# Routed experts of the second layer: three unequal parts, rows loaded six blocks ahead, pairs combined at the end by ScalarE and TensorE

### What is the reference?

```python
logits = xt @ gate_w.T
scores = softmax(logits)
idx = top_k(scores + gate_b, 2)[1]
weights = take_along_axis(scores, idx)
cw = sum(one_hot(idx, 8) * weights[..., None], axis=1)
h1 = einsum('td,efd->etf', xt, w1) + b1
h3 = einsum('td,efd->etf', xt, w3) + b3
y = einsum('etf,edf->etd', swiglu(h1 * h3), w2) + b2
routed = einsum('te,etd->td', cw, y)
shared = swiglu((xt @ sw1.T + sb1) * (xt @ sw3.T + sb3)) @ sw2.T + sb2
x = x + gb * (routed + shared)
```

### What does the change do?

The parts become 1,024, 2,048 and 1,024 tokens: 15 + 23 + 15 = 53 routed blocks instead of 46. The order becomes 8 shared blocks, the first part's 15, 2 shared, the other 38 routed, 6 shared. Five blocks' weights and six blocks' rows are asked for at the start, and then each loop asks for weights, stores a block and asks for rows six blocks ahead, with four row buffers. The counts of tokens before each token are summed by quarters. The routed blocks' biases are selected by TensorE and ScalarE, where VectorE did it. VectorE no longer combines inside the loop: after the last block ScalarE multiplies all 64 gathered rows by their weights, TensorE adds pairs in PSUM, with the experts' second bias for shared blocks whose sum was not seeded with it, and VectorE adds the sums.

```diff
-PARTS = 2
-PT = NT // PARTS
-RB = 2 * PT * P // SLOTS + NE1 - 1
-NROUTED = PARTS * RB
+QT = 8
+PART_QUARTERS = (1, 2, 1)
+PT = [QT * q for q in PART_QUARTERS]
+RB = [2 * t * P // SLOTS + NE1 - 1 for t in PT]
+NROUTED = R0[PARTS]
...
-    NW, NX, NY, NGOT = 5, 4, 4, 8
-    AFTER = NW
-    SHARED_FIRST, SELECT_AT, IN_LOOP, EVERY = 11, 4, 8, 2
-    ORDER = ([("shared", i) for i in range(SHARED_FIRST)] + [("routed", m) for m in range(NROUTED)]
-             + [("shared", i) for i in range(SHARED_FIRST, NSHARED)])
+    NW, NX, NY, NGOT = 5, 4, 4, 4
+    SHARED_FIRST, SHARED_THEN = 8, 2
+    SLOTS_AHEAD = NX + 2
+    SEEDED = SHARED_FIRST
+    SELECT_AT = 2
+    ORDER = (shared(0, SHARED_FIRST) + routed(0, RB[0]) + shared(SHARED_FIRST, SHARED_FIRST + SHARED_THEN)
+             + routed(RB[0], NROUTED) + shared(SHARED_FIRST + SHARED_THEN, NSHARED))
...
-            load_slots(0)
+            for m in range(NW):
+                load_weights(m)
+            for m in range(SLOTS_AHEAD):
+                load_slots(m)
             for m in range(NROUTED):
-                if m + 1 < NROUTED:
-                    load_slots(m + 1)
-                load_weights(m)
-                if m >= AFTER:
-                    store(m - AFTER)
-            for m in range(NROUTED - AFTER, NROUTED):
+                if m + NW < NROUTED:
+                    load_weights(m + NW)
                 store(m)
+                if m + SLOTS_AHEAD < NROUTED:
+                    load_slots(m + SLOTS_AHEAD)
...
+            for k in range(NT):
+                act.wait_ge(got_in[k % NGOT], 32 * ring(k, NGOT))
+                for r in range(2):
+                    A.activation(got[:, 2 * k + r, :], got[:, 2 * k + r, :], ACT.Copy, scale=wt[:, r, k:k + 1])\
+                     .then_inc(weighted, 1)
...
-            def select_biases():
...
-            def combine(k):
-                dve.wait_ge(got_in[k % NGOT], 32 * ring(k, NGOT))
-                for r in range(2):
-                    v.scalar_tensor_tensor(acc[:, k, :], got[:, 2 * k + r, :], wt[:, r, k:k + 1], acc[:, k, :],
-                                           ALU.mult, ALU.add).then_inc(combined, 1)
...
             def finish(j):
                 ts = slice(j * TPB, (j + 1) * TPB)
+                dve.wait_ge(summed, j + 1)
+                chain(v.tensor_tensor(acc[:, ts, :], acc[:, ts, :],
+                                      pm[SUMS_IN[j]][:, :].rearrange("p (q e) -> p q e", q=TPB), ALU.add))
                 chain(v.tensor_tensor(acc[:, ts, :], acc[:, ts, :],
                                       mod[:, 1, 5 * P:6 * P].unsqueeze(1).to_broadcast([P, TPB, P]), ALU.mult))
                 v.tensor_tensor(x[:, ts, :], x[:, ts, :], acc[:, ts, :], ALU.add).then_inc(x_final, 1)
...
+            dve.wait_ge(y_taken, N)
+            for j in range(NBLK):
+                finish(j)
...
-                    if kind == "shared":
+                    seeded = kind == "shared" and i < SEEDED
+                    if seeded:
                         mm(Y[n % 2][:, cols], cwT[:, k * P:(k + 1) * P], b2[:, :], start=True, stop=False)
...
+            for j in range(NBLK):
+                for q in range(TPB):
+                    k = j * TPB + q
+                    bank = pm[SUMS_IN[j]][:, q * P:(q + 1) * P]
+                    seeded = k < HALVES * SEEDED
+                    if not seeded:
+                        mm(bank, cwT[:, k * P:(k + 1) * P], b2[:, :], start=True, stop=False)
+                    for r in range(2):
+                        pe.wait_ge(weighted, 2 * k + r + 1)
+                        last = mm(bank, ident[:, :], got[:, 2 * k + r, :], start=(seeded and r == 0), stop=(r == 1))
+                last.then_inc(summed, 1)
```

More of the change, by code:

```diff
@@ L41 @@
 NSHARED = NB * SEQ // SLOTS
-RB = 2 * PT * P // SLOTS + NE1 - 1
-NROUTED = PARTS * RB
-MOST = PT * P // SLOTS
+QT = 8
+QUARTERS = NT // QT
+PART_QUARTERS = (1, 2, 1)
+PARTS = len(PART_QUARTERS)
+PT = [QT * q for q in PART_QUARTERS]
+T0 = [sum(PT[:s]) for s in range(PARTS + 1)]
+RB = [2 * t * P // SLOTS + NE1 - 1 for t in PT]
+R0 = [sum(RB[:s]) for s in range(PARTS + 1)]
+NROUTED = R0[PARTS]
+MOST = max(PT) * P // SLOTS
+PART_OF = [s for s in range(PARTS) for _ in range(RB[s])]
 class Chain:
@@ L322, in _ @@
                 sp.dma_start(hs[s].rearrange("(n p) e -> p n e", p=P),
-                             nought[:, :].unsqueeze(1).to_broadcast([P, RB * HALVES, P])).then_inc(hs_zeroed, 16)
+                             nought[:, :].unsqueeze(1).to_broadcast([P, RB[s] * HALVES, P])).then_inc(hs_zeroed, 16)
             sp.wait_ge(hs_zeroed, 16 * PARTS)
@@ L1267, in experts1 @@
     WCOLS = 5 * P
-    NW, NX, NY, NGOT = 5, 4, 4, 8
+    NW, NX, NY, NGOT = 5, 4, 4, 4
     N = NSHARED + NROUTED
-    AFTER = NW
-    SHARED_FIRST, SELECT_AT, IN_LOOP, EVERY = 11, 4, 8, 2
-    ORDER = ([("shared", i) for i in range(SHARED_FIRST)] + [("routed", m) for m in range(NROUTED)]
-             + [("shared", i) for i in range(SHARED_FIRST, NSHARED)])
+    SHARED_FIRST, SHARED_THEN = 8, 2
+    SLOTS_AHEAD = NX + 2
+    SEEDED = SHARED_FIRST
+    SELECT_AT = 2
+    shared = lambda lo, hi: [("shared", i) for i in range(lo, hi)]
+    routed = lambda lo, hi: [("routed", m) for m in range(lo, hi)]
+    ORDER = (shared(0, SHARED_FIRST) + routed(0, RB[0]) + shared(SHARED_FIRST, SHARED_FIRST + SHARED_THEN)
+             + routed(RB[0], NROUTED) + shared(SHARED_FIRST + SHARED_THEN, NSHARED))
     place_of = {b: n for n, b in enumerate(ORDER)}
@@ L1285, in experts1 @@
         W = [sb(f"w1_{p}", [P, WCOLS]) for p in range(NW)]
-        ball = sb("b1_all", [P, NALL, 4])
-        bsel = sb("b1_sel", [P, NROUTED, 4])
-        bprod = sb("b1_prod", [P, NROUTED, 4, NE1])
+        b1_shared = sb("b1_shared", [P, 4])
+        b1_rows = sb("b1_rows", [NE1, 4 * P])
+        b1_sel = sb("b1_sel", [P, 4, NROUTED])
+        owni = sb("owni", [P, 1], I32)
+        own = sb("own", [P, 1])
+        mine = sb("mine", [NE1, NROUTED])
         gw = sb("gw1", [P, NE1])
@@ L1296, in experts1 @@
         fulls = sb("fulls", [P, MOST])
-        numberi = sb("numberi", [P, RB], I32)
-        number = sb("number", [P, RB])
+        numberi = sb("numberi", [P, max(RB)], I32)
+        number = sb("number", [P, max(RB)])
         expi = sb("expi", [P, NE1], I32)
@@ L1305, in experts1 @@
         chosen = sb("chosen", [P, NT, NE1])
-        upto = [sb(f"upto{i}", [P, PARTS, PT + 1, NE1]) for i in range(2)]
+        upto = [sb(f"upto{i}", [P, QUARTERS, QT, NE1]) for i in range(2)]
         top = sb("top1", [P, NT])
@@ L1319, in experts1 @@
         pos = sb("pos", [P, 2, NT], U32)
-        done = sb("done", [P, PARTS, RB, NE1])
-        eidf = sb("eidf", [P, PARTS, RB])
-        eid = sb("eid", [P, PARTS * RB], I32)
+        done = sb("done", [P, NROUTED, NE1])
+        eidf = sb("eidf", [P, NROUTED])
+        eid = sb("eid", [P, NROUTED], I32)
         acc = sb("acc1", [P, NT, P])
@@ L1344, in experts1 @@
         ll_raw, ll_ready, gl_ready, a_ready = sem("ll_raw"), sem("ll_ready"), sem("gl_ready"), sem("a_ready")
-        y_ready, y_taken, combined = sem("y_ready1"), sem("y_taken"), sem("combined")
-        x_final, stored = sem("x_final"), sem("stored")
+        y_ready, y_taken, sel_ready = sem("y_ready1"), sem("y_taken"), sem("sel_ready")
+        weighted, summed, x_final, stored = sem("weighted"), sem("summed"), sem("x_final"), sem("stored")
         norm = Normed(nc, sb, keep["norm_sems"], 2, keep, 1, 1, hT, pm[0:2], "z")
         XT, G1, L1, G3, L3, Y = pm[0:2], pm[2], pm[3], pm[4], pm[5], pm[6:8]
-        SPOTS = pm[6]
+        SPOTS, COUNTS = pm[6], pm[7]
+        SUMS_IN = (2, 3, 4, 5, 0, 1, 6, 7)
         block = ctx.enter_context(nc.Block())
-        CONSTS = 6
-        STEPS = PT.bit_length() - 1
+        CONSTS = 7
+        STEPS = QT.bit_length() - 1
         def ring(m, n):
@@ L1362, in bias @@
         def bias(n, c):
-            kind, i = ORDER[n]
-            return ball[:, NE1, c:c + 1] if kind == "shared" else bsel[:, i, c:c + 1]
+            kind, m = ORDER[n]
+            return b1_shared[:, c:c + 1] if kind == "shared" else b1_sel[:, c, m:m + 1]
         @block.sync
@@ L1369, in _ @@
             for dst, src in ((gw[:, :], d["gw1"]), (gb[:, :], d["gb1"].to_broadcast([P, NE1])),
-                             (b2[:, :], d["b2"]), (ball[:, :, :], d["eb1"].rearrange("e p c -> p e c"))):
+                             (b2[:, :], d["b2"]), (b1_shared[:, :], d["eb1"][NE1, :, :]),
+                             (b1_rows[:, :], d["eb1"][0:NE1, :, :].rearrange("e p c -> e (p c)"))):
                 sp.dma_start(dst, src).then_inc(w_in, 16)
@@ L1380, in load_weights, with rows @@
                   .then_inc(routed_in[m % NW], 16)
+            def rows(t, m):
+                s = PART_OF[m]
+                lo = (m - R0[s]) * SLOTS
+                return t[s][lo:lo + SLOTS, :].rearrange("(o p) e -> p o e", o=HALVES)
             def load_slots(m):
-                if m % RB == 0:
```

(152 more changed lines are left out.)

### What does the profiler show before the change?

One profiled execution on the slowest core, in us unless ns is written; L12 is line 12 of the kernel. 1 busy time (PEld: TensorE's weight loads), 2 busy tenths in 40 slices (PEclk: granted clock), 3 DMA queues, 4 the chain that ended last, 5 costly groups with the idle time before them and its releaser, 6 DMA issues. The chain is left out here.

```text
span 1877.0 us, 41566 instructions
## 1 busy us (share of the span) xinstructions
PE 1441.6 (77%) x15014; PEld 987.7 (53%) x15014; DVE 1325.7 (71%) x3609; ACT 910.0 (48%) x2099; POOL 613.1 (33%) x586
## 2 busy tenths in 40 slices
PE   1277776776569289999999999999999455299390
PEld 0177766666544145555555555555555343187370
DVE  6699999999559736666666666666666674078285
ACT  1455555555121226666666666666666122066160
POOL 3496666662103224111111111111110317601515
PEclk7688888888679599999999999999999757599595
DMA  1400000000000012111111111111110001248352
GB/s 68 120 10 1 1 1 1 1 1 1 12 1 1 17 17 32 30 29 29 27 30 30 29 30 30 29 31 29 30 27 8 15 1 48 74 129 235 95 145 81
DMA packets 146372, 71.53 MB, mean 38 GB/s; under 512 B 95218, under 2 KB 131588, under 8 KB 146052
## 3 DMA queue, kind: packets, MB, share of 16 engines
q1 hardware_dynamic: 141508, 60.62, 14.7%
q0 software_dynamic: 4096, 8.40, 1.6%
q10 hardware_dynamic: 576, 0.07, 0.0%
HBM read 38.11 MB, written 18.35 MB: 30 GB/s over the span
## 5 line engine op out<-in xcount | busy, mean ns | idle before, releaser
L1178 DVE TENSOR_REDUCE ntop<-score 128x1 f32<-128x512 f32 x512 | 317.8, 683 | 251.9 <-PE score L1059 251.9
L1137 ACT ACTIVATE prob<-score,ntop 128x512 f32<-128x512 f32 x512 | 317.4, 688 | 268.5 <-DVE ntop L1178 268.5
L391 ACT ACTIVATE hist<-zp 128x168 f32<-128x168 f32 (+1 forms) x768 | 224.5, 313 | 171.2 <-DVE zp L359 170.5
L1095 PE MATMUL turned<-ident,prob 128*128 128x128 f32 x2048 | 268.4, 280 | 1.8 <-DVE probT L1121 1.8
L441 PEld LDWEIGHTS py<-hist,diagC 128*128 128x128 f32 x2048 | 260.2, 212 | 0.0
L441 PE MATMUL py<-hist,diagC 128*128 128x128 f32 x2048 | 260.0, 295 | 0.0
L1059 PE MATMUL score<-ks,qs 64*128 64x512 f32 x1024 | 255.6, 618 | 0.0
L411 POOL TENSOR_TENSOR xb<-xc,Bm 128x1024 f32<-128x1024 f32 x128 | 244.9, 1954 | 1.3
L1095 PEld LDWEIGHTS turned<-ident,prob 128*128 128x128 f32 x2048 | 218.9, 141 | 49.0 <-issue 28.1
L354 DVE TENSOR_TENSOR gp<-hist,Ap 128x168 f32<-128x168 f32 (+1 forms) x768 | 229.1, 327 | 15.0 <-POOL xb L411 15.0
L359 DVE TENSOR_TENSOR zp<-gp,xb 128x168 f32<-128x168 f32 (+1 forms) x768 | 232.4, 332 | 0.0
(11 more groups left out here) (293 smaller groups left out, 1592.7 us busy)
## 6 DMA issues: line engine op xcount, KB each, us to landing
w<-in_ew SPq DMA_DIRECT2D x46, 320.0 KB
tb<-in_table SPq DMA_DIRECT2D x64, 127.1 KB
sorted_h<-nought SPq DMA_DIRECT2D x2, 2944.0 KB, 17.1
xs<-sorted_h SPq DMA_DIRECT2D x46, 128.0 KB
sorted_y<-ysb SPq DMA_DIRECT2D x46, 128.0 KB
rel_q<-q_sb SPq DMA_DIRECT2D x256, 8.0 KB
ks<-k_sb SPq DMA_DIRECT2D x32, 128.0 KB
key_q<-q_sb SPq DMA_DIRECT2D x248, 8.0 KB
```

Of the source, the lines that this page charges most:

```text
L391: nc.scalar.activation(hist[:, par, u, lo:hi], zp[j][:, 0:hi - lo], ACT.Tanh)\
L1095: last = nc.tensor.transpose(turned_ps[BANK[e]][:, j * P:(j + 1) * P], prob[G % 2][e][:, j * P:(j + 1) * P], ident[:, :])
L1137: nc.scalar.activation(prob[G % 2][e][:, :], score_ps[r][:, :], ACT.Exp, bias=ntop[:, G % 2, e:e + 1]).then_inc(prob_ready, 1)
L1178: v.tensor_reduce(ntop[:, G % 2, e:e + 1], score_ps[r][:, :], AX.X, ALU.max, negate=True)\
```

### How long did it take before?

| | before |
|---|---|
| median of three runs | 1883.79 us (1879.9 to 1886.7) |
| the profiled execution | 1878.73 us, span 1877.0 us |
| mean granted TensorE clock | 0.864 |
| busy TensorE / VectorE / ScalarE / GpSimd | 77% / 71% / 48% / 33% |
| the second layer's experts | 1495 to 1877 us of the span |
| scatters issued | 1551.0 to 1632.0 us, 64 |
| gathers issued | 1728.6 to 1860.6 us, 64 |

### What happened to the run time?

The kernel now needs 1.6% more time.

The changed kernel takes 1911.2 us (median of 9 runs, 1903.8 to 1918.3) against 1881.75 us (median of ten) for the kernel before: 29.5 us slower, ratio 1.0156 with a 95% interval of 1.0136 to 1.0177. The forecast was 1880 us.

The account below looks back on a forecast made before the run. It took GpSimd's indirect transfers, which nearly stop the other engines, and the last gathers with little beside them as the bounds. Its terms summed to +2 us; a few off for ScalarE's pass gave 1880 us, range 1855 to 1903.

Parts of the forecast that it names:

- a sum of +2 us: Second layer's experts: -6 + 17 - 7 + 8 - 20 + 10; a few us taken off for a shorter ScalarE pass.
- these gathers: First part's 16 gathers, a new stream in the middle: first 12 us or so run free, so +8 us.
- Seven more routed blocks: Routed blocks between the streams: seven more at 2.43 us each, +17 us.
- Weights and rows asked for earlier: Routed blocks: earlier requests may spare half a dozen microseconds of waits, -7 us, with the weight ring as deep as before.
- Shared blocks moved: After the scatters, which let about seven shared blocks through: three leading ones go, two return in the middle, -6 us.
- The last stream: Last gathers, one every 1.25 us: the stream halves, 16 x 1.25 = -20 us.
- The end behind the last gather: ScalarE weighs 64 rows, 20 to 26 us, then 4 for last addition and store, where 16 stood: +10 us.
- the long stream in the middle: Second part's 32 gathers: they keep their stall of about 30 us, with no term in the sum.
- The forecast's own worst case: New middle stream stalls its whole 20 us, seven blocks bring weight waits: 1900 us; slower by over 0.3% had 0.35.

### Why was the prediction wrong?

The forecast was 1880 us, 4 us faster, from a sum of +2 us; the change made the kernel 29.5 us slower (1911.2 us). The mechanism was named rightly, that the other engines nearly stop while GpSimd issues indirect transfers. The sizes of four terms were wrong, all on the same side.

The main cause is the third part. With two parts of 2,048 tokens again and everything else as changed, the kernel took 1897.5 us, 13.7 us less: about half of the loss. With VectorE combining as before, two parts took 1892.9 us and three 1919.6: 26.7 us less. The 13.7 are near the net that the traces give, +18 us for seven more blocks, +14 for a stall under the new stream of gathers in the middle, -20 for the shorter last stream. That GpSimd's stream is the stall is shown: with a plain copy of the same megabyte in the place of the 16 gathers (which leaves out the sorting back) the kernel took 1900.5 us, 10.7 less than the changed one, though the copy held up two later blocks by some 5 us. The forecast gave these gathers +8, on the reckoning that the first 12 us of a stream run free. The trace after shows 24.6 us for four blocks that need 10.6, a stall of 14 us in a stream of 19.

- Seven more routed blocks, forecast +17 us: 7 x 2.64 = 18 us. Right.
- Weights and rows asked for earlier, forecast -7 us: nothing. Outside the streams a block took 2.63 us before and 2.64 after. The term took the 3.48 us of a weight transfer on the chain of waits for a wait; the chain counts a transfer even where the engine behind it had other work. TensorE's matmuls had waited 1.5 us for weights in all, so there was no more to gain; after the change they waited 3.3 us for rows. The weight ring stayed five deep.
- Shared blocks moved, forecast -6 us: +3, of which 2.4 are not the change's (the second layer began that much later in the profiled execution). The first routed block came only 2.0 us earlier (1659.9 against 1661.9), because only four blocks came through the scatters by 1640 us where it had been six; the two blocks in the middle then cost 5 us. The forecast had taken seven blocks through the scatters as given, though the change also puts new work there: requests for five blocks' weights and four blocks' rows, and a bias selection over TensorE and ScalarE. With two parts, VectorE's combining and the shared blocks' places all put back, the kernel still took 1888.8 us, 6.4 us over the one before, and the same two blocks were missing, 7.5 us at the pace of a shared block. That part of the loss is measured; which of the new work causes it is open. The places by themselves were no loss: with the old ones put back alone the kernel took 1918.7 us, 7.5 more than the changed one, with intervals that overlap.
- The last stream, forecast -20 us: 39.6 us from first to last gather became 19.0. Right.
- The end behind the last gather, forecast +10 us: 31.3 us against 16.4, so +15. The forecast priced ScalarE, at most 0.40 us a row, and took some 6 us more off its sum because a row might take less. It did take less, 0.29 (18.8 us for all 64), and that gained nothing, because TensorE set the pace: it took 1.05 us for each of the last 16 tiles, against 0.60 for the first 16, because the bias matmul of eight shared blocks had moved there. An added engine on the last path was not priced.

With the term of -1 us for the long stream in the middle, which stayed as forecast, that is 18 + 0 + 3 + 14 - 1 - 20.5 + 14.9 = 28 us of the 29.3 us between the two spans. The forecast's own worst case, 1900 us, had the new stream stall for its whole 20 us and the seven blocks wait for weights. The stall was 14 us, and no matmul of the routed blocks waited for weights; the time passed 1900 us by the early requests that gained nothing, the shared blocks that came through late and the end.

The new end was not a mistake of engines. With VectorE combining and three parts the kernel took 1919.6 us, 8 us more than the changed one, with intervals that overlap; with two parts VectorE's combining took 1892.9 against 1897.5 us, again with intervals that overlap. The shorter stream hides less work, and what it does not hide is paid behind it, whichever engine does it: in the trace before, VectorE combined 16 of the 32 tiles under the last gathers, and only eight behind them. Half a stream less saved 20 us of gathers, and the end behind it grew by 15.

### What carries over to other kernels?

Splitting work finer to shorten a tail pays its price at every boundary: here 18 us of padding blocks and 14 us of a new stall against 20 us of stream, of which 15 came back behind the last gather. Before pricing a new stage at the end, list what ran under the stretch that gets shorter, and price every engine of the new stage, not only the first. A wait on the chain is a gain only as far as the waiting engine's own idle time shows it.

### What did the runs show of the hardware?

While GpSimd issues indirect transfers, it is the hand-overs between engines that become slow, and not the instructions of ScalarE and VectorE. In the trace after, during the scatters (timeline; in brackets the idle time before and who ended it):

```profile
1591.40 0.80 PE L1735 MATMUL pz<-w_shared,a 128*128 128x128 f32 x2
1608.40 0.37 ACT L1503 COPY acc<-pz 128x256 f32<-128x256 f32 x1 [21.22 <-remote]
...
1620.11 0.48 DVE L1608 SCALAR_TENSOR_TENSOR gg<-pz,b_shared,g 128x256 f32<-128x256 f32 x1 [32.09 <-issue]
```

TensorE's matmul ends at 1592.2 us; ScalarE's copy of its result, which waits for nothing else, starts 16 us later and takes its usual 0.37. The DMA engines are not full meanwhile. The DMA view of 1584 to 1616 us (packets, MB, share of 16 engines) has one queue at work, and no instruction packet:

```profile
q0 software_dynamic: 819, 1.65, 16.0%
```

In the trace before, VectorE's wait for its own last result took about 1.05 us under the end of the last gathers:

```profile
1859.71 0.35 DVE L1616 SCALAR_TENSOR_TENSOR acc<-got,wt,acc 128x128 f32<-128x128 f32 x1 [1.05 <-DVE acc L1616]
```

It is not so through the whole stream: at 1834.70 us, under the same gathers, eight such instructions took 3.05 us together. What delays the hand-overs is open; the releasers "remote" and "issue" say only that the profile shows none. The Trainium skill ("SBUF — State Buffer", section "SBUF: two separate sides") says that among the engines only VectorE and GpSimd contend, over a shared port, and that TensorE and ScalarE wait on no one. ScalarE's row above does not fit a port as the only cause: of its 21.22 us without work, 16 came after the matmul that it waited for had ended.

A stage of matmuls behind a stall also hangs on TensorE's clock. The granted clock stood at 0.50 (1.2 GHz) while TensorE was nearly idle under the scatters, busy 4.97 of 32 us. Behind the last gathers it was 0.89 over the stretch in the trace of the changed kernel, where a tile with its bias matmul took 1.05 us, and 0.50 throughout in one execution of the kernel with two parts, where it took 1.87 us and the end was 11 us longer.
